# A recommender forward pass on one core: when POOL gathers the second block's first embeddings, and when ScalarE loads its sigmoid table

## What was changed

Two edits. In `released_by` block 1's pair 0 has no release any more, so that its eight gathers follow block 0's at once; pair 1 takes the release that pair 0 had, pair 2 waits for `emb(0,9)`, pair 3 for `pair(0,1)`; pairs 4 to 6 and the later blocks are unchanged. On ScalarE the sigmoid of one column goes ahead of the first weight copy, and reads `vals` (written by POOL's third instruction of the program) in place of `b2s`.

```diff
 def released_by(n, m):
 
-    if n == 0:
+    if n == 0 or (n, m) == (1, 0):
         return None
     if m == 0:
-        return ("gram", 0) if n == 1 else ("l2", n - 2, 3)
-    done = (("emb", 0, 8), ("pair", 0, 0), ("pair", 0, 3), ("emb", 1, 14), ("l2", 0, 0), ("look", 1, 15)) if n == 1 else \
+        return ("l2", n - 2, 3)
+    done = (("gram", 0), ("emb", 0, 9), ("pair", 0, 1), ("emb", 1, 14), ("l2", 0, 0), ("look", 1, 15)) if n == 1 else \
         (("gram", n - 1), ("emb", n - 1, 11), ("pair", n - 1, 0), ("emb", n, 14), ("l2", n - 1, 0), ("look", n, 15))
     return done[m - 1]
...
+            act.wait_ge(s_vals, 1)
+            nc.scalar.activation(warm[:], vals[:, 0:1], ACT.Sigmoid)
             for u in range(AHEAD):
                 weight_hi(u)
             act.wait_ge(s_const, 32)
-            nc.scalar.activation(warm[:], b2s[:, 0:1], ACT.Sigmoid)
             to_quads = None
```

## What the kernel has to compute

```python
e = emb_tables[jnp.arange(F)[None, :], x]          # B=1024, F=32, D=64
gram = jnp.einsum('bid,bjd->bij', e, e)
cross = gram[:, iu, ju]                            # 496 pairs
h = jnp.concatenate([e.reshape(B, F * D), cross], axis=1)
h = jax.nn.relu(h @ W1 + b1)                       # 1024 wide
h = jax.nn.relu(h @ W2 + b2)                       # 512 wide
return jax.nn.sigmoid(h @ W3 + b3)                 # 1000 wide
```

## Where the time went without the edit

| what | us |
|---|---|
| median of three runs | 418.56 |
| the profiled execution, its own time | 420.34 |
| its span, first to last instruction | 418.5 |
| TensorE busy | 384.7 (92%) |
| DVE busy | 287.2 (69%) |
| ScalarE busy | 249.2 (60%) |
| POOL busy | 231.3 (55%) |

### Its profile

One profiled execution on the slowest core, in us unless ns is written; L12 is line 12 of the kernel. 1 busy time (PEld: TensorE's weight loads), 2 busy tenths in 40 slices (PEclk: granted clock), 3 DMA queues, 4 the chain that ended last, 5 costly groups with the idle time before them and its releaser, 6 DMA issues.

```text
span 418.5 us, 7537 instructions
## 1 busy us (share of the span) xinstructions
PE 384.7 (92%) x2906; PEld 323.6 (77%) x2906; DVE 287.2 (69%) x503; ACT 249.2 (60%) x394; POOL 231.3 (55%) x219
## 2 busy tenths in 40 slices
PE   0499887996999997998999999999999999999996
PEld 0487766885888986886889988888888988878894
DVE  4769996865478664856768766867688666754752
ACT  3466555636467575725776676637767668544642
POOL 6877770486777777487668773487677710000000
PEclk9889998996999999999999999999999999999999
DMA  7955766397755866397885967497875866496502
GB/s 238 292 148 148 204 198 212 102 287 248 214 178 161 262 199 200 120 280 234 243 252 170 263 208 219 145 259 244 275 230 165 239 199 204 168 282 200 160 38 98
DMA packets 34866, 85.65 MB, mean 205 GB/s; under 512 B 6544, under 2 KB 13648, under 8 KB 34320
## 3 DMA queue, kind: packets, MB, share of 16 engines
q1 hardware_dynamic: 28048, 78.22, 59.4%
q0 software_dynamic: 6784, 6.96, 7.8%
HBM read 76.86 MB, written 8.29 MB: 203 GB/s over the span
## 4 chain that ended last, share of the span: by engine, by line
PE 55%; POOL 21%; DMA 7%; issue 7%; DVE 4%; ACT 2%; SPq 2%; POOLq 0%; DVEq 0%; ACTq 0%
POOL emb L427 21%; PE h1p L677 11%; PE h1p L679 10%; PE h1p L678 10%; DMA gc<-gram_scratch 4%; PE misc L746 3%; PE misc L670 3%; PE misc L672 3%; PE misc L671 3%; PE misc L679 3%; PE misc L677 3%; PE misc L678 3%; SPq L392 2%; PE misc L714 2%; DMA emb<-tables_dram,idx 2%
## 5 line engine op out<-in xcount | busy, mean ns | idle before, releaser
L427 POOL DMA_INDIRECT emb<-tables_dram,idx x212 | 230.5, 1087 | 104.2 <-issue 62.2
L562 DVE TENSOR_TENSOR wsplit<-wraw,wsplit 128x512 fp32r<-128x512 f32 (+1 forms) x224 | 143.7, 685 | 67.5 <-ACT wsplit L445 66.4
L445 ACT CAST wsplit<-wraw 128x1024 fp32r<-128x1024 f32 (+1 forms) x112 | 117.2, 1048 | 36.7 <-PE h1p L679 19.4
L677 PE MATMUL h1p<-wsplit,xhi 128*128 128x512 f32 x256 | 106.2, 415 | 0.0
L679 PE MATMUL h1p<-wsplit,xhi 128*128 128x512 f32 x256 | 102.6, 401 | 0.0
L678 PE MATMUL h1p<-wsplit,xlo 128*128 128x512 f32 x256 | 102.4, 400 | 0.0
L679 PEld LDWEIGHTS h1p<-wsplit,xhi 128*128 128x128 f32 x256 | 49.0, 192 | 12.0
L677 PEld LDWEIGHTS h1p<-wsplit,xhi 128*128 128x128 f32 x256 | 49.1, 192 | 10.6 <-issue 0.2
L678 PEld LDWEIGHTS h1p<-wsplit,xlo 128*128 128x128 f32 x256 | 49.4, 193 | 10.1
L457 ACT COPY z<-misc 64x256 f32<-64x256 f32 (+1 forms) x108 | 41.8, 387 | 25.2 <-DVE xlo L568 24.2
L724 PE MATMUL misc<-hot,wsplit 128*128 128x256 f32 x176 | 26.9, 302 | 14.1 <-DVE wsplit L559 10.9
(11 more groups left out here) (49 smaller groups left out, 461.4 us busy)
## 6 DMA issues: line engine op xcount, KB each, us to landing
wraw<-w_dram SPq DMA_DIRECT2D x96, 512.0 KB, 4.5
wraw<-w_dram SPq DMA_DIRECT2D x16, 500.0 KB, 4.0
wraw<-tables_dram SPq DMA_DIRECT2D x11, 512.0 KB, 4.7
gram_scratch<-dg SPq DMA_DIRECT2D x4, 1024.0 KB, 5.1
out_dram<-res SPq DMA_DIRECT2D x16, 250.0 KB, 2.2
emb<-tables_dram,idx POOLq DMA_INDIRECT x212, 3.9
xb<-xt_dram SPq DMA_DIRECT2D x11, 256.0 KB, 5.0
gc<-gram_scratch SPq DMA_DIRECT2D x16, 64.0 KB
```

Of the source, the lines that this page charges most:

```text
L427: nc.gpsimd.indirect_dma_start(emb[:, n % 2, k, t, f * D:(f + 1) * D], None, tables, bass.IndirectOffsetOnAxis(ap=idx[:, BT * n + t, 2 * k ...
L445: nc.scalar.copy(whi(u % RING, w), wraw[:, u % RAWS, 0:w]).then_inc(s_whi, 1)
L562: last = nc.vector.tensor_tensor(wlo(u % RING)[:, part], wraw[:, u % RAWS, part], whi(u % RING)[:, part].bitcast(fp32), ALU.subtract)
L677: nc.tensor.matmul(dst, hi, whi(slot)[:, cols], start=start, stop=False, skip_group_check=True)
```

## On the chip

Run time went down by 0.87%.

| kernel | median us | ratio to the kernel before | 95% interval |
|---|---|---|---|
| both edits | 415.97 (414.68 to 417.6) | 0.9913 | 0.9884 to 0.9942 |
| both edits, again | 415.48 | 0.9905 | 0.9875 to 0.9936 |
| release table alone | 415.71 | 0.9918 | 0.9882 to 0.9954 |
| sigmoid ahead alone | 419.33 | 1.0006 | 0.9981 to 1.0032 |

The kernel before, run beside them in four sets, had medians of 419.75, 419.06, 419.55 and 419.81 us; the 418.56 of the three runs ahead of the prediction was a low draw. The forecast of 416.8 missed the measured time by 0.8 us, but the difference that it rested on, 1.7 us, by more: 0.87% and 0.95% of 419.5 are 3.7 and 4.0 us.

A forecast was written before the change was run, and what follows sets the result against it. The prediction took POOL's gathers to lead the first 63 us and TensorE to be the bound from block 1 on, so only its waits counted. 418.56 - 2.28 (wait) + 0.56 (sigmoid) = 416.8 us, range 415.0 to 418.1.

The forecast's parts named there:

- The wait ahead of `tr(1,6)`: TensorE, block 1: last gather lands at 151.5, 5.7 us ahead of demand at 157.24; the wait goes whole, -2.28 us.
- The first place: TensorE at 95.79: `tr(1,0)` runs at 94.07, but `pair(0,0)` still waits for `gclo`, about 3.3 us in one; gain nothing.
- Why POOL was late: POOL, block 1: stood from 101.20 to 103.77 for `pair(0,0)`, then issued pairs 2 to 6 unbroken, last landing at 159.48.
- The moved gathers' own cost: Eight gathers, 256 KB, between weight loads from 63.3 to about 73.3: taken as nothing, 0 to 0.2 kept; 1.2 us at most.
- The sigmoid: Block 0's eighth gather, at 14.88, starts inside DVE's second pair of subtractions and takes 0.56 us more; bounds 0 and 1.56.
- my first rival: The sigmoid costs nothing: the eighth gather slips through as before, 418.56 - 2.28 = 416.3 us; chance 0.24.
- end with the subtractions: POOL beside DVE: stretched gathers end with the subtractions, held against the skill's rule by which the sigmoid edit costs nothing.
- My sign of being wrong: Any of: `tr(1,6)` still waits, `gclo` at another distance from the products, block 0 ending over 1 us later or any earlier.
- a case of its own: Clock gives more: TensorE's half-clock stretch behind the `tr(1,6)` wait goes too, 1.65 us more, 415.2; chance 0.12.
- The slower rival: After 3.3 us of undivided idleness the second `pair` step also runs at 1.2 GHz: +2.4, 419.2 us; chance 0.09.
- two pairs block: DVE's two back-to-back pairs hold block 0's eighth gather as long as at 10.37: +1.56, 417.8 us; chance 0.11.
- nothing gained: Block 1's pair 6 is still late, releases or slower gathers eating 5.7 us; only the sigmoid's cost remains, 419.1; chance 0.06.

The follow-up runs named there:

- put-back experiment: Both edits, but block 1's pair 6 released after `emb(1,15)` in place of `look(1,15)`; 422.17 us, ratio 1.0064 to the kernel before.
- the later releases alone: Kernel before with only block 1's pairs 2 and 3 on their new releases, `emb(0,9)` and `pair(0,1)`, no gather moved ahead; ratio 0.9969.
- block 2's first late: Both edits, but block 2's first pair of gathers held until `l3(0,1)`; ratio 0.9913 to the kernel before.
- two half-edits: Against the kernel before: only pairs 2 and 3 of block 1 on new releases, 0.9969; only pair 0 moved, pair 1 taking its release, 0.998.

## Review

### Why the prediction was right, and where it was off

*The wait ahead of `tr(1,6)`.* Right. POOL restarted at 106.87 (forecast 106.7), pair 6 began at 139.99 (139.5), the wait of 2.28 went, and TensorE kept it to the end. That the restart came so near is luck: `pair(0,0)` began 1.2 us later than in the trace of before, and it and `pair(0,1)` took 0.9 us less; in the other two traces POOL restarted at 102.86 and 106.21. The wait was there in every trace with the old table, at 2.25 to 2.33. The put-back experiment shows that it is the cause of most of the gain.

*The first place.* Right: `tr(1,0)` early is worth nothing, since `gclo` ends the wait. Moving the pair alone made no difference that can be told, and from the second half of block 0's products to `pair(0,0)` it takes 22.1 us on the mean in the traces without the moved pair and 22.2 in those with it.

*Why POOL was late.* Half right. I put it down to the stop of 2.56 us for `pair(0,0)` and would have expected the later releases alone to mend it; they took off 0.9 of 2.3. The length of the stop does not matter: the wait is as long in the traces in which POOL stood 0.42 us or not at all. The moved pair, which the prediction needed only as a lead, is as necessary.

*The moved gathers' own cost.* Taken as 0 to 0.2. The stage from the first to the second half of block 0's products took 5.03 in the first trace of before and 5.19 with both edits, 0.16 more; over all traces it took 5.02 to 5.13 without the moved gathers and 5.04 to 5.21 with them. Block 0's first product comes 0.5 us later on the mean in the traces with them, with single values that overlap (68.83 to 70.79 against 69.27 to 71.64); whether that is theirs stays open.

*The sigmoid.* The step that failed: "The gather of 14.88 now starts inside the second pair ... 0.56 us more". ScalarE and DVE did as forecast, one table load ahead of 3 us and the pairs touching at 14.33, but the gather took 1.00:

```profile
0.73 1.28 ACT L513 ACT_TABLE_LOAD   x1 [0.73 <-PEq L875]
2.02 0.20 ACT L513 ACTIVATE warm<-vals 128x1 f32<-128x1 f32 x1
...
13.25 1.04 ACT L445 CAST wsplit<-wraw 128x1024 fp32r<-128x1024 f32 x1 [0.26 <-DMA wraw<-w_dram]
...
13.03 1.29 DVE L560 TENSOR_TENSOR wsplit<-wraw,wsplit 128x512 fp32r<-128x512 f32 x2 [0.97 <-ACT wsplit L443]
14.33 1.29 DVE L563 TENSOR_TENSOR wsplit<-wraw,wsplit 128x512 fp32r<-128x512 f32 x2
...
13.19 1.35 POOL L427 DMA_INDIRECT emb<-tables_dram,idx  x1 [0.31 <-issue]
14.84 1.00 POOL L427 DMA_INDIRECT emb<-tables_dram,idx  x1 [0.30 <-issue]
```

0.06 more, not 0.56: it slipped through, as my first rival had it. It did start inside the second pair, but 0.51 us into it, ahead of the second of the two subtractions; the row I took for the nearest, the gather of 129.45, started 0.60 us into its pair, where the second begins. The trace of the kernel before has a nearer row, a gather 0.54 us into a pair:

```profile
58.96 1.29 DVE L562 TENSOR_TENSOR wsplit<-wraw,wsplit 128x512 fp32r<-128x512 f32 x2 [0.63 <-ACT wsplit L445]
...
59.50 0.97 POOL L427 DMA_INDIRECT emb<-tables_dram,idx  x1 [0.30 <-issue]
```

It took 0.97 and ended 0.2 us behind its pair; that of 129.45 ended 0.8 behind. So the price was there to be read, and the prediction's "end with the subtractions" was too loose. In two other traces with the sigmoid ahead (wait put back, block 2's first late) the eighth gather started 0.35 and 0.32 us into the pair and took 1.16 and 1.19. (The Trainium skill, "SBUF — State Buffer", section "Who interferes with whom", had the same outcome for another reason, no stall at all beside a subtraction; the 1.35 of the gather at 13.19, beside the one at 13.03, still speaks against that reason.) That rival (416.3) is also the nearest to the measured 415.97.

`tr(0,0)` did start 0.70 us later, at 20.47, near the 0.5 that the prediction gave as a sign, but not for its reason: from the start of the eighth gather to `tr(0,0)` it took 5.63 us in place of 4.89. The next weight load went out 1.2 us sooner, which may have slowed the gather's landing; that was not tested. SP's row before, and with both edits:

```profile
16.88 0.33 SPq L345 DMA_DIRECT2D wraw<-w_dram  x1
```

```profile
15.65 0.33 SPq L345 DMA_DIRECT2D wraw<-w_dram  x1
```

Block 0 ended later in this trace (first product at 71.64 against 70.79), but with the release table alone it came at 71.00 and in the second trace with both edits at 69.27, so that this is the spread between executions and not shown to be the sigmoid's. My sign of being wrong, block 0 over 1 us later or any earlier, could decide nothing: the four traces of the kernel before spread over 2 us themselves. ScalarE's 1.41 us are hidden, as said: POOL and the landing of its gathers lead that stage.

*The size.* The term that was mis-sized is the wait's. Its stage is longer by 2.4 to 2.5 us, not 2.28. Behind it the clock fell in two of the six traces with a wait of 2.25 to 2.33, for 1.5 us each, 0.5 on the mean. I had seen the possibility and gave it a chance of 0.12 as a case of its own, on the word of one trace; it belonged into the sum as a share. Together about 3.0 of 3.7 to 4.0. The stage to `pair(1,0)` averages 21.8 in those six traces and 21.2 in the six without the wait; the single values overlap (21.16 to 23.22 against 21.14 to 21.60), and whether this 0.6 belongs to the change stays open. The mean spans of these two groups of six differ by 3.3 us; what is left up to 3.7 to 4.0 is within the intervals.

*The slower rival.* In no trace did the clock fall for longer after the undivided wait than in the first trace of before, where `pair(0,0)` ran at half the clock throughout. In the first trace with both edits it was at half for a shorter time, behind a wait of 3.67 us:

```profile
100.00:103.30 3.30, 3.30 (x9) 2.61 (x8) 3.17 (x8) 1.67 (x3) 2.51 (x3) 0.50 0.80 245
103.50:163.00 59.50, 59.50 (x333) 51.27 (x332) 39.89 (x69) 41.23 (x70) 42.18 (x41) 1.00 0.70 203
```

The two other traces with both edits lie to either side, the second at full clock behind a wait of 3.55, the third at half for the whole of `pair(0,0)` behind one of 3.60:

```profile
96.80:100.10 3.30, 3.30 (x15) 2.66 (x16) 3.17 (x8) 2.14 (x4) 2.48 (x3) 1.00 0.87 239
```

```profile
97.60:102.70 5.10, 5.10 (x12) 4.08 (x13) 4.83 (x10) 3.41 (x8) 3.44 (x4) 0.50 0.71 227
```

From `pair(0,0)` to the first `th` they took 15.67, 14.13 and 16.66, against 15.65 to 16.62 in the four traces of before.

The other rivals (two pairs block, nothing gained) fell with the rows above.

### What to carry to other kernels

A queue that paces itself by releases can be late for two reasons at once, its start and a lock on the way; moving work ahead pays only if the lock moves too, and each half alone may measure as nothing. Ask which single transfer TensorE waits for last, put it back late once, and see whether the whole gain goes: here that tied the gain to the wait, which two half-edits had left unclear. And take a short wait of TensorE at its length plus a share of the clock's fall behind it.

### What the runs showed of the hardware

Whether the clock falls behind a wait of about 2 us is not fixed by its length. In one trace, with both edits, it was at half behind a wait of 1.99 us that ended at 41.73, and stayed full behind one of 2.33 that ended at 63.62:

```profile
42.00:45.30 3.30, 3.30 (x11) 2.73 (x10) 3.27 (x9) 1.53 (x2) 2.39 (x4) 0.50 0.67 196
...
63.70:67.00 3.30, 3.30 (x16) 2.50 (x16) 2.10 (x4) 2.65 (x6) 2.69 (x3) 1.00 0.89 281
```

How long a gather takes goes with how far into a pair of DVE's subtractions (lines 559 and 562) it starts. In the trace of the kernel before it took 1.32 to 1.41 us when it started 0.1 to 0.2 us into a pair (seven gathers); 0.97 to 1.01 at 0.50 to 0.55 us (four), or 2.79 to 2.81 there where another pair followed at once (three); 1.45 to 1.50 at 0.60 to 0.66 us (five; a sixth took 0.94); and 0.94 to 1.00 at 1.2 to 1.3 us (21).

One case is not settled by the start. Beside the same four subtractions of DVE, two pairs on end, the sixth gather took 2.50 us when it started at 10.39 and 1.30 when it started at 10.34; TensorE's first transposes then stood 3.4 us apart. But with the release table alone it started at 10.35, beside the same subtractions, and took 2.50:

```profile
10.35 2.50 POOL L427 DMA_INDIRECT emb<-tables_dram,idx  x1 [0.30 <-issue]
```

What decides between the two was not tried.
